# Reordering the calls of all engines in an eight-core fused four-layer kernel

**Trace summary.** One profiled execution on the slowest core, in us unless ns is written; L12 is line 12 of the kernel. 1 busy time (PEld: TensorE's weight loads), 2 busy tenths in 40 slices (PEclk: granted clock), 3 DMA queues, 4 the chain that ended last, 5 costly groups with the idle time before them and its releaser, 6 DMA issues.

```text
span 168.1 us, 3105 instructions; the slowest of 8 cores (165.9 to 168.1 us)
## 1 busy us (share of the span) xinstructions
PE 155.6 (93%) x1147; PEld 137.7 (82%) x1147; DVE 111.4 (66%) x300; ACT 99.7 (59%) x213; POOL 50.1 (30%) x47
## 2 busy tenths in 40 slices
PE   6669999999999998999899999999789989799992
PEld 2336768879999998998789878899679968799992
DVE  0858799847889868999992564858647456415131
ACT  3413627998777626354338649859458367777700
POOL 7201066157110655064356355101510510100000
PEclk9978999999999999999999999999999999999999
DMA  4999996398029300007700300000000000000012
GB/s 123 284 308 344 332 331 245 96 245 323 3 73 304 126 4 0 0 2 209 290 5 0 125 4 0 0 0 4 0 2 0 2 0 4 0 0 0 4 36 89
DMA packets 5070, 16.46 MB, mean 98 GB/s; under 512 B 544, under 2 KB 1696, under 8 KB 4672
## 3 DMA queue, kind: packets, MB, share of 16 engines
q1 hardware_dynamic: 5056, 16.27, 30.1%
HBM read 15.74 MB, written 0.52 MB: 97 GB/s over the span
## 4 chain that ended last, share of the span: by engine, by line
PE 79%; DVE 9%; DMA 4%; issue 2%; ACT 2%; POOL 1%; SPq 1%; DVEq 0%
PE bank L1011 18%; PE bank L1044 17%; PE bank L809 10%; PE bank L822 5%; DMA wmod_a<-in_wmod_a 4%; PE bank L831 4%; PE bank L851 3%; PE bank L1184 3%; PE bank L825 3%; PE bank L863 2%; PE bank L1062 2%; PE bank L1149 2%; PE bank L1074 2%; PE bank L1164 1%; PE bank L935 1%
## 5 line engine op out<-in xcount | busy, mean ns | idle before, releaser
L481 POOL TENSOR_TENSOR w_lo_ff<-w_ring,w_hi_ff 128x1024 fp32r<-128x1024 f32 x10 | 24.3, 2434 | 30.5 <-ACT w_hi_ff L579 30.5
L645 ACT ACTIVATE g_hi<-bank,first 128x256 fp32r<-128x256 f32 x40 | 17.1, 488 | 9.1 <-PE bank L1011 9.0
L1652 DVE TENSOR_TENSOR g_lo<-bank,g_hi 128x512 fp32r<-128x512 f32 x20 | 13.5, 687 | 11.7 <-ACT bank L648 11.7
L488 POOL TENSOR_TENSOR rstd<-var_eps,half_neg 128x2 f32<-128x2 f32 x12 | 8.3, 691 | 39.5 <-DVE var_eps L1442 20.6
L1044 PE MATMUL bank<-w_hi_ff,g_hi 128*128 128x256 f32 x80 | 19.9, 285 | 0.0
L1044 PE MATMUL bank<-w_lo_ff,g_hi 128*128 128x256 f32 x80 | 19.7, 282 | 0.0
L648 ACT ACTIVATE bank<-bank,first 128x256 f32<-128x256 f32 x40 | 16.7, 474 | 0.0
L1044 PEld LDWEIGHTS bank<-w_hi_ff,g_hi 128*128 128x128 f32 x80 | 15.2, 190 | 0.3 <-ACT g_hi L645 0.2
L831 PE MATMUL bank<-quiet 128*128 128x512 bf16 x44 | 14.1, 442 | 1.4 <-POOL quiet L452 1.4
L1044 PEld LDWEIGHTS bank<-w_lo_ff,g_hi 128*128 128x128 f32 x80 | 15.2, 190 | 0.0
L1011 PE MATMUL bank<-h_hi,w_hi_ff 128*128 128x256 f32 x80 | 13.2, 289 | 1.5 <-issue 1.0
(11 more groups left out here) (226 smaller groups left out, 382.9 us busy)
## 6 DMA issues: line engine op xcount, KB each, us to landing
w_ring<-in_piece SPq DMA_DIRECT2D x13, 512.0 KB, 8.1
wmod<-in_wmod SPq DMA_DIRECT2D x1, 1536.0 KB, 17.4
wmod_r<-in_wmod_r SPq DMA_DIRECT2D x1, 1024.0 KB, 11.4
wmod<-in_wmod SPq DMA_DIRECT2D x1, 1024.0 KB, 20.9
adj<-in_adj SPq DMA_DIRECT2D x2, 440.0 KB, 7.9
wmod_a<-in_wmod_a SPq DMA_DIRECT2D x1, 768.0 KB, 7.5
X<-in_x SPq DMA_DIRECT2D x2, 256.0 KB, 5.8
w_qpart<-in_w_qpart SPq DMA_DIRECT2D x1, 512.0 KB, 11.4
```

The source lines that it names most:

```text
L481: pool.tensor_tensor(piece(w_lo, i), w_ring[:, i % RING, 0:PIECES[i][2]], piece(w_hi, i), ALU.subtract).then_inc(w_lo_ready, 1)
L488: pool.tensor_tensor(rstd[:, own], var_eps[:, own], half_neg[:, :], ALU.pow).then_inc(rstd_ready[b], 1)
L645: act.activation(g_hi[b][:, 2 * j + i, :], bank[:, i * NTOK:(i + 1) * NTOK], MLPS[n][1], bias=col(f"{n}_b1", 2 * j + i)).then_inc(g_ready[ ...
L1652: dve.tensor_tensor(g_lo[b][:, 2 * j:2 * j + 2, :].rearrange("p m n -> p (m n)"), PS[2 + u][:, :], g_hi[b][:, 2 * j:2 * j + 2, :].rearrang ...
```

**Starting point.**

| | before |
|---|---|
| time, median of 3 runs | 170.32 us (169.96 to 170.51) |
| time of the profiled execution | 169.93 us |
| its span on the slowest core (core 1) | 168.1 us |
| spans of all cores | 165.9 to 168.1 us |
| TensorE (PE) busy | 155.6 us, 93% |
| VectorE (DVE) busy | 111.4 us, 66% |
| ScalarE (ACT) busy | 99.7 us, 59% |
| GpSimd (POOL) busy | 50.1 us, 30% |
| TensorE's share of the chain that ended last | 79% |

**Reference program.**

```python
# x: (16, 256, 256), t = cond_1024: (16, 256); four layers one after the other
# layer 0: S5 state space block, then an MLP of width 1024
mod = t @ Wm + bm
shift_a, scale_a, gate_a, shift_ff, scale_ff, gate_ff = jnp.split(mod, 6, axis=-1)
y_mod = _ln(y) * (1 + scale_a[:, None]) + shift_a[:, None]
y = y + gate_a[:, None] * _s5(y_mod, ...)          # scan over the 256 tokens, 64 complex states
...
y = y + gate_ff[:, None] * (gelu(y_mod @ W1 + b1) @ W2 + b2)
# layer 1: graph attention, 16 heads, two directions, 20 keys, then relu
self_feat = vcq @ W_self.T + b_self
for d in range(2):
    output = output + _gat_attention(self_feat, A.sum(-1), A @ w_bias + b_bias, Wq[d], bq[d], ...)
x = exp_v + relu(output)
# layer 2: norm, two-matrix block (256 wide), norm, MLP of width 512, both gated
x = x + gate_msa[:, None] * (gelu(norm @ ssm_w1 + ssm_b1) @ ssm_w2 + ssm_b2)
x = x + gate_mlp[:, None] * (gelu(norm2 @ ff_w1 + ff_b1) @ ff_w2 + ff_b2)
# layer 3: self-attention with one head of 256, then an MLP of width 1024
x = x + softmax(Q @ K.T * D ** -0.5) @ V @ proj_w + proj_b
x = x + gelu(h @ mlp_w1 + mlp_b1) @ mlp_w2 + mlp_b2
```

**Change tried.** The lists of calls of the five engines and the list of transfers are put into another order. The set of calls is the same, and no function is changed. The hunks below are cut; hunks left out move single calls of the same kind in the stages between and in the last part of the lists.

```diff
@@ -411,33 +411,33 @@
             ov = out.rearrange("b (t p) d -> p (b t) d", p=P)
             load(X[:, 0:T, :], xv[:, 0:T, :], L["x0"])
             load(first[:, :], A["first"], L["small"])
+            load(X[:, T:NT, :], xv[:, T:NT, :], L["x1"])
             load(wmod_a[:, :, :], A["wmod_a"], L["wmod_a"])
             load(s5_b[:, :, :, :], A["s5_b"], L["s5_b"])
-            load(X[:, T:NT, :], xv[:, T:NT, :], L["x1"])
+            load(s5_c[:, :, :], A["s5_c"], L["s5_c"])
             load(wmod_r[:, :, :], A["wmod_r"], L["wmod_r"])
-            load(s5_c[:, :, :], A["s5_c"], L["s5_c"])
             load_bias()
+            load_piece(0)
             load(w_qpart[:, :, :], A["w_qpart"], L["w_qpart"])
-            load_piece(0)
             load_piece(1)
             load(wmod_2[:, :, :], A["wmod_2"], L["wmod_2"])
+            load_adj(0)
+            load_piece(3)
             load_piece(2)
             load(wmod_3[:, :, :], A["wmod_3"], L["wmod_3"])
-            load_piece(3)
-            load_piece(5)
-            load_adj(0)
             load_piece(4)
             load_adj(1)
-            load(w_vproj[:, :, :], A["w_vproj"], L["w_att"])
-            load(w_gat_k[:, :, :], A["w_gat_k"], L["w_gat"])
-            load_piece(8)
-            load_piece(6)
             load_piece(7)
             load_ssm()
+            load_piece(5)
+            load_piece(6)
+            load_piece(8)
+            load(w_gat_k[:, :, :], A["w_gat_k"], L["w_gat"])
+            load(w_vproj[:, :, :], A["w_vproj"], L["w_att"])
+            load_piece(10)
             load_piece(12)
-            load_piece(10)
+            load_piece(9)
             load_piece(11)
-            load_piece(9)
             load_piece(13)
             store(0)
             store(1)
...
@@ -496,8 +496,8 @@
                     .then_inc(gb["w_ready"][b], 1)
 
             constants()
+            inv_stds("s5", 0)
             clear_bias()
-            inv_stds("s5", 0)
             inv_stds("s5", 1)
             piece_lo(0)
             inv_stds("ff0", 0)
...
@@ -704,13 +704,13 @@
             s5_modulate(0)
             s5_diagonal(0)
             s5_scaled()
+            mod_rows("r")
+            s5_diagonal(1)
+            s5_modulate(1)
             bias_round()
-            mod_rows("r")
             piece_hi(0)
-            s5_modulate(1)
+            mod_rows("q")
             s5_result(0)
-            mod_rows("q")
-            s5_diagonal(1)
             piece_hi(1)
             input_hi("ff0", 0)
             input_full("ff0", 0)
@@ -720,56 +720,56 @@
             piece_hi(2)
             hidden("ff0", 0, 1)
             piece_hi(3)
-            mod_rows("3")
-            s5_result(1)
             gate_rows(2)
             hidden("ff0", 0, 2)
+            mod_rows("3")
+            gate_rows(3)
+            s5_result(1)
...
@@ -1235,51 +1235,51 @@
                           [(att_exps[b][:, m, t * P:(t + 1) * P], att_vals[b][:, m, :]) for m in range(T)], out_psum[b])
 
             first_warm(10)
-            front_warm(2)
             s5_open(0)
             front_warm(2)
-            mod_rows_a()
-            mod_columns("a")
             front_warm(2)
             transposes("s5", 0)
             front_warm(2)
+            front_warm(2)
+            s5_open(1)
+            front_warm(2)
             transposes("s5", 1)
             front_warm(2)
+            mod_rows_a()
             front_warm(2)
-            front_warm(2)
+            mod_columns("a")
+            gate_rows(0)
+            transposes("s5", 2)
             front_warm(2)
             s5_in_mm(0)
-            s5_open(1)
+            transposes("s5", 3)
             mod_rows_r()
             s5_skip(0)
-            transposes("s5", 2)
-            gate_rows(0)
+            front_warm(2)
             mod_columns("r")
-            front_warm(2)
-            transposes("s5", 3)
+            s5_skip(1)
             s5_out_mm(0)
             mod_rows_q()
             s5_in_mm(1)
             mod_columns("q")
-            s5_skip(1)
             transposes("ff0", 0)
             transposes("ff0", 1)
             gate_rows(1)
             mod_rows_2()
+            up("ff0", 0, 1, ("hi",), first=True)
             up("ff0", 0, 0, ("hi",), first=True)
-            up("ff0", 0, 1, ("hi",), first=True)
             mod_columns("2")
             up("ff0", 0, 0, ("h_lo", "w_lo"), last=True)
             up("ff0", 0, 1, ("h_lo", "w_lo"), last=True)
             s5_out_mm(1)
+            gate_rows(2)
             up("ff0", 0, 2, ("hi",), first=True)
+            up("ff0", 0, 2, ("h_lo", "w_lo"), last=True)
             mod_rows_3()
-            up("ff0", 0, 2, ("h_lo", "w_lo"), last=True)
             up("ff0", 0, 3, ("hi",), first=True)
-            gate_rows(2)
+            gate_rows(3)
             up("ff0", 0, 3, ("h_lo", "w_lo"), last=True)
             mod_columns("3")
-            gate_rows(3)
             down_hi("ff0", 0, 0)
             transposes("ff0", 2)
             transposes("ff0", 3)
@@ -1305,30 +1305,31 @@
             gat_k(0)
             gat_q(0, 1)
             gat_q(0, 0)
+            gat_nz(1)
+            gat_open(0, 0)
             gat_transposes(2)
             gat_transposes(3)
-            gat_nz(1)
             gat_scores(0, 0)
             gat_self(1)
             gat_scores(0, 1)
-            gat_open(0, 0)
             gat_k(1)
+            gat_q(1, 0)
             gat_open(0, 1)
             gat_q(1, 1)
-            gat_q(1, 0)
             gat_v(0)
             gat_scores(1, 0)
-            gat_open(1, 0)
-            gat_open(1, 1)
+            gat_v(1)
+            gat_scores(1, 1)
             gat_wT(0, 0, 0)
-            gat_scores(1, 1)
             gat_wT(0, 0, 1)
             gat_wT(0, 1, 0)
+            gat_open(1, 0)
             gat_wT(0, 1, 1)
             gat_out(0, 0)
-            gat_v(1)
+            gat_open(1, 1)
+            vp_row()
             gat_out(0, 1)
-            vp_row()
+            vp_product(0)
             gat_wT(1, 0, 0)
             gat_wT(1, 0, 1)
             ssm_open(0)
...
@@ -1406,19 +1406,19 @@
             up_hi("ff3", 0, 3)
             up_hi("ff3", 1, 1)
             up_hi("ff3", 1, 0)
-            up_lo("ff3", 1, 0)
+            up_lo("ff3", 1, 1)
             up_lo("ff3", 0, 3)
             down_hi("ff3", 0, 0)
-            up_lo("ff3", 1, 1)
+            up_lo("ff3", 1, 0)
             down_hi("ff3", 0, 1)
+            up_hi("ff3", 1, 3)
+            up_lo("ff3", 1, 3)
+            down_lo("ff3", 0, 0)
             up_hi("ff3", 1, 2)
             up_lo("ff3", 1, 2)
-            up_hi("ff3", 1, 3)
-            down_lo("ff3", 0, 0)
-            up_lo("ff3", 1, 3)
+            down_lo("ff3", 0, 1)
             down_hi("ff3", 1, 0)
             down_lo("ff3", 1, 0)
-            down_lo("ff3", 0, 1)
             down_hi("ff3", 1, 1)
             down_lo("ff3", 1, 1)
 
...
@@ -1850,61 +1850,61 @@
             norm_stats("s5", 0)
             s5_inverse()
             s5_decay()
+            norm_rows("s5", 0)
             s5_angles()
-            norm_rows("s5", 0)
+            norm_stats("s5", 1)
+            norm_rows("s5", 1)
             mods_a()
             s5_table()
+            s5_skips()
             s5_weights()
-            norm_stats("s5", 1)
-            s5_skips()
             s5_rotate(0)
-            norm_rows("s5", 1)
+            s5_outputs()
             s5_scan(0)
-            s5_outputs()
+            s5_gated(0)
             s5_states(0)
-            s5_gated(0)
             mods_ff0()
+            s5_gated(1)
             norm_stats("ff0", 0)
-            s5_gated(1)
             silu()
             norm_rows("ff0", 0)
             mods_q()
             s5_rotate(1)
             input_lo("ff0", 0)
             s5_scan(1)
+            mods_2()
             s5_states(1)
-            mods_2()
             bias_split()
             hidden_lo("ff0", 0, 0)
             hidden_lo("ff0", 0, 1)
             norm_stats("ff0", 1)
+            label_counts(0)
             norm_rows("ff0", 1)
+            mods_3()
             label_products(0)
...
@@ -1915,26 +1915,26 @@
             gat_bias(0, 0)
             gat_max(0, 0)
             gat_sfT(1)
-            gat_shift(0, 0)
             gat_bias(0, 1)
             gat_sf_lo(1)
+            gat_max(0, 1)
+            gat_keys(1)
+            gat_shift(0, 0)
+            gat_shift(0, 1)
             gat_KB(1)
-            gat_max(0, 1)
             gat_q1(1)
+            gat_VB(0)
             gat_sum(0, 0)
-            gat_shift(0, 1)
-            gat_VB(0)
             gat_bias(1, 0)
             gat_sum(0, 1)
             gat_max(1, 0)
             gat_bias(1, 1)
             gat_shift(1, 0)
             gat_max(1, 1)
-            gat_keys(1)
+            gat_VB(1)
             gat_shift(1, 1)
             gat_sum(1, 0)
             gat_sum(1, 1)
-            gat_VB(1)
             gat_residual(0)
             norm_stats("ssm", 0)
```

(76 more changed lines are left out.)

**Predicted.** The prediction took TensorE to bound the kernel, with unchanged work, so gains come only where it idles or runs slowly. It summed 170.3 - 2.7 (front) + 0.5 (graph attention) = 168.1 us, range 166.0 to 170.6 us.

**Effect.** The kernel now needs 1.3% less time.

| | before | after |
|---|---|---|
| time, median | 170.14 us (4 runs, 169.21 to 170.51) | 167.61 us (4 runs, 167.31 to 168.13) |
| ratio after to before, 95% interval | | 0.9865 (0.9833 to 0.9898) |
| profiled execution | 169.93 us | 167.69 us |
| its span on the slowest core | 168.1 us (core 1) | 165.8 us (core 2) |
| spans of all cores | 165.9 to 168.1 us | 164.8 to 165.8 us |

A forecast was written before the change was run, and what follows sets the result against it.

The forecast's parts named there:

- Where the gain is made: Front up to the first ff0 product: 2.7 us gained; engine orders behind keep their distances, so most reaches the end.
- The wait for wmod_a and the clock: TensorE's largest single wait, 2.7 us, gets filled with work; about 1.3 us gained from zero products no longer slow.
- The delay of wmod_a: Front loads: wmod_a about 0.8 us later, since 256 KB of x go before it.
- The s5 queue order ... I count as even: The s5 queue order, counted with the attention and the last MLP as neither gain nor loss.
- The graph attention: First shift, and GpSimd's first weights, come later on VectorE; TensorE waits 0.8 us there before; 0.5 us added.
- The sum: Whole kernel: 170.3 us less 2.7 us in the front plus 0.5 us in the graph attention gives 168.1 us.
- The rival of the forecast: Graph attention: delayed first exponentials hold TensorE up 3.5 us instead of 0.5 us, giving 171.1 us; chance of slower 0.16.

**Why the prediction was right, and where steps of it missed.**

The forecast was 168.1 us; measured are 167.61 us, 1.35% under the kernel before. Main cause: the front of the kernel, up to 28 us, was rearranged so that TensorE no longer idles long for the first modulation weights (`wmod_a`) and no longer waits for the ff0 modulation. With the new order in the front alone the kernel took 167.87 us (ratio 0.9862 to before), with the new order only behind it 170.15 us (0.9995).

- Where the gain is made. The forecast put it all into the front and let the later stages keep their distances. Right in the main: from the first ff0 product to the end the cores need 137.8 to 138.2 us before and 137.7 to 137.9 us after.
- The wait for wmod_a and the clock. The forecast filled the 2.7 us wait and gave 1.3 us to zero products that no longer run slowly after a gap. The mechanism was right, but it works on single cores, which the forecast did not say: it read one core, and the metric is the slowest of eight. Of the profiled cores of the kernel before only core 1, which idled 2.69 us, was granted 0.81 and then 0.77 of the clock, and its zero product pairs took 1.06 us against 0.60 us on core 2, which idled 1.75 us. In 25 of 29 executions of the kernel before at least one core had a mean granted clock of 0.991 or less, and such cores ended 1.3 us behind the others in the middle (168.3 against 167.0 us). With four pairs of zero products moved into that wait and nothing else changed, no core did in nine of ten executions, and those give a ratio of 0.9968 (median 169.38 us). That the clock follows activity is also what the Trainium skill states ("TensorE: Matmul & The Clock Gate", Part 1): the lower level is the default, and activity releases the higher one. The two stretches agree, with 0.77 after the long idle time and 1.00 after the short one.
- The delay of wmod_a was mis-sized: 0.8 us forecast, about 1.5 us measured at its product (middle of the cores 9.2 us before, 10.7 us after). Its data landed about 1.3 us later. Of this, 0.5 us is the later issue, at 2.27 and not at 1.80 us, which the forecast left out; the other 0.8 us is what it had given to the 256 KB of x. On four cores of the changed kernel no wait for wmod_a is listed at all, since the work now ahead of it ends later than the data lands. The way from there to the first s5 product did shrink, from 4.79 to 3.53 us, but it starts so late that this product came at 13.75 to 14.91 us and not near 13.8 us on all cores, and that the middle of the cores gained nothing up to the s5 output product (20.4 us before and after).
- "The s5 queue order ... I count as even": this step failed. With the new order only up to the first s5 product the kernel took 168.78 us (0.991); the order behind it, up to ff0, is worth the other 0.9 us. From the s5 output product to ff0 the cores needed 7.70 to 8.71 us before and 6.94 or 6.95 us after. Two moves make most of it. First, in the kernel before, a 0.17 us VectorE operation of the ff0 modulation, or one of those behind it, took 1.5 to 2.3 us beside GpSimd's 2.35 us subtraction of weight piece 0 on seven of eight cores, and TensorE waited 0.2 to 0.9 us; the one core without such an operation, core 4, needed 7.70 us. In the changed kernel the subtraction starts behind the chain, and all eight cores show 0.17 us. With ScalarE's copy of that piece moved later by itself, the operation took 0.17 us on every core, which shows the subtraction as its cause, though that kernel took 171.39 us because the subtraction then met the next chain. Second, the skip product of batch 1 now stands in a wait of TensorE for VectorE; with it put back alone, the way from the first s5 product to ff0 grew by 0.35 us on every core and the kernel took 168.12 us (0.9877). In that kernel the stretch from the s5 output product to ff0 took 7.72 or 7.73 us on all cores, the value of the one undisturbed core before, so the long operation had cost the others up to 1.0 us. Some 0.2 us ahead of the s5 output product come from other moves of this part, which were not tried singly. The Trainium skill ("SBUF — State Buffer", Who interferes with whom) says that GpSimd and VectorE share a pair of ports: a `tensor_scalar` in a two-port mode and a GpSimd instruction take it in turn, the later one waiting for the whole instruction of the other, and a VectorE operation with two inputs in SBUF contends with GpSimd's reads. The rows agree: on core 2 before, the small operation ends 0.03 us behind the subtraction.
- The graph attention. This step failed too. The forecast added 0.5 us because the late first shift would keep TensorE waiting for GpSimd's weights. That wait fell, from 0.8 to 0.5 us, and TensorE's whole idle time between the first ff0 product and the 256-wide block of layer 2 fell from 1.3 to 0.9 us. The block is reached 0.5 us later (62.5 against 62.0 us behind the first ff0 product), but by moved work: a weight product of about 0.9 us, which stood inside the block, now stands ahead of it. The next stage, ff2, is reached 0.6 us earlier (73.6 against 74.2 us), and all later stages together gain about 0.2 us in the middle of the cores (137.9 to 137.7 us).
- The sum. It came out near by luck in part. The front gave 2.1 us on the slowest core of the profiles (30.18 to 28.09 us) and not 2.7 us, and the 0.5 us set against it were not lost; the two errors cancel. Inside the front the first s5 product of the slowest core came 1.1 us later than the forecast 13.8 us, while the way from there to ff0, for which the forecast's two times leave 13.7 us, took 13.2 us.

The rival of the forecast, a hold of 3.5 us in the graph attention, did not come: TensorE's products wait there at most 0.5 us for GpSimd's weights.

**What to carry to other kernels.**

Where the time is that of the slowest of eight cores, read every core of the profile: one core with a lower granted clock behind a wait that the others have too, but shorter, can set the time, and work moved into that wait can remove it. When a stage is reached later, look whether work was moved ahead of it before calling it a loss. Look for small VectorE operations that take ten times their usual time and see whether they end with a long GpSimd operation; then move the start of the GpSimd operation, but follow the whole row of its later calls, because a subtraction that is moved away from one chain may meet the next. Here that cost 2.6 us (171.39 against 168.78 us).

**What the runs showed of the hardware that was not expected.**

- An idle time of TensorE of 2.41 to 2.88 us, in the middle of work, was followed by the lower clock on cores 0 and 6 of the kernel with the old front and the new later stages; cores that idled 2.1 to 2.2 us in the same execution kept the higher one. But in the kernel in which ScalarE copies weight piece 0 later, an idle time of 1.9 us, for the second half of the normed rows xn, was followed by it on four of eight cores, so the length of one wait does not decide it.
- Two VectorE operations of xn, 0.73 us together, took 2.77 us when GpSimd's subtraction began 0.28 us behind the start of the first, and 0.74 us when it began 0.52 us behind it: the second operation had then already begun.
- Putting 256 KB ahead of a 768 KB load at the start of the kernel made the second land about 1.3 us later, 0.5 us of it because it was issued later.
